# Attention on one core: the order of VectorE's operations within a step

**Profile.** How to read it: one execution, slowest core, us unless ns; L and a number is a source line. 1 busy time by engine, 2 the same in 40 slices (tenths; PEclk the granted TensorE clock), 3 DMA queues, 4 the chain that set the end, 5 groups by cost and what they waited for, 6 DMA issues and landing times. The chain is left out here.

```text
span 1541.3 us, 27801 instructions
## 1 busy us (share of the span) xinstructions
PE 1289.2 (84%) x8732; PEld 1133.9 (74%) x8732; DVE 1048.6 (68%) x2092; ACT 853.4 (55%) x1875; POOL 705.8 (46%) x718
## 2 busy tenths in 40 slices
PE   4899899899899899999999996132298899999966
PEld 3798788798798798898887895121055799999954
DVE  3777777777777777777777774800022799999946
ACT  3565666555665565665655553400011799999932
POOL 3443533433534434434334200277600688888850
PEclk9999999999999999999999995565579899999978
DMA  6320131010321100322100000042200888888868
GB/s 218 96 71 1 55 117 41 21 63 1 90 82 52 43 29 1 112 61 75 39 1 1 1 1 31 32 103 103 93 0 2 256 264 258 261 261 261 257 207 264
DMA packets 100291, 151.26 MB, mean 98 GB/s; under 512 B 10410, under 2 KB 73038, under 8 KB 100196
## 3 DMA queue, kind: packets, MB, share of 16 engines
q1 hardware_dynamic: 89156, 124.75, 27.0%
q0 software_dynamic: 11040, 25.30, 4.8%
HBM read 92.51 MB, written 62.46 MB: 101 GB/s over the span
## 5 line engine op out<-in xcount | busy, mean ns | idle before, releaser
L484 DVE TENSOR_REDUCE neg_max<-scores 128x1 f32<-128x256 f32 (+7 forms) x256 | 192.9, 754 | 179.5 <-PE scores L596 179.3
L402 ACT ACTIVATE pt_hi<-pt 128x512 fp32r<-128x512 f32 (+3 forms) x384 | 174.6, 490 | 243.2 <-PE pt L605 241.2
L452 DVE TENSOR_TENSOR pt_lo<-pt,pt_hi 128x512 fp32r<-128x512 f32 (+3 forms) x384 | 201.7, 553 | 24.9 <-ACT pt_hi L402 19.1
L524 PE MATMUL o_ps<-pt_hi,v_hi 128*128 128x256 f32 (+1 forms) x640 | 194.9, 304 | 26.9 <-DVE o_lo L460 26.4
L375 ACT ACTIVATE probs<-scores,neg_max 128x256 f32<-128x256 f32 (+7 forms) x256 | 190.1, 742 | 30.0 <-DVE neg_max L484 29.4
L336 POOL TENSOR_TENSOR turned<-taken,cos 128x512 f32<-128x512 f32 x80 | 107.7, 1346 | 170.2 <-ACT taken L385 170.0
L525 PE MATMUL o_ps<-pt_lo,v_hi 128*128 128x256 f32 (+1 forms) x640 | 180.8, 283 | 0.0
L526 PE MATMUL o_ps<-pt_hi,v_lo 128*128 128x256 f32 (+1 forms) x640 | 180.2, 282 | 0.0
L605 PE MATMUL pt<-ident,probs 128*128 128x128 f32 x1152 | 170.0, 275 | 10.2 <-ACT probs L375 7.3
L339 POOL TENSOR_TENSOR turned<-turned,turn_sin 128x512 f32<-128x512 f32 x80 | 102.5, 1281 | 132.5 <-DVE turn_sin L493 132.5
L328 POOL TENSOR_TENSOR q_lo<-turned,q_hi 128x512 fp32r<-128x512 f32 x64 | 82.7, 1293 | 174.4 <-ACT q_hi L412 174.4
(11 more groups left out here) (186 smaller groups left out, 3661.0 us busy)
## 6 DMA issues: line engine op xcount, KB each, us to landing
rows_dram<-empty SPq DMA_DIRECT2D x32, 919.1 KB
up_raw<-in_up SPq DMA_DIRECT2D x69, 368.0 KB
x_in<-rows_dram SPq DMA_DIRECT2D x68, 258.0 KB
parts<-results_dram SPq DMA_DIRECT2D x16, 768.0 KB, 9.7
down_raw<-in_down SPq DMA_DIRECT2D x69, 128.0 KB
down_raw<-in_down_tail SPq DMA_DIRECT2D x69, 112.0 KB
w_raw<-in_w SPq DMA_DIRECT2D x8, 768.0 KB, 8.5
x_raw<-in_xT SPq DMA_DIRECT2D x8, 512.0 KB, 4.8
```

What stands on the lines that cost most here:

```text
L402: nc.scalar.activation(pt_hi[m // 2 % 2][:, a:z, P * (m % 2):P * (m % 2) + P], pt_ps[c % 2][:, 0:P * (z - a)].rearrange("p (k q) -> p k q" ...
L452: nc.vector.tensor_tensor(pt_lo[m // 2 % 2][part], pt_ps[c % 2][:, 0:P * (z - a)].rearrange("p (k q) -> p k q", q=P), pt_hi[m // 2 % 2][pa ...
L484: nc.vector.tensor_reduce(neg_max[:, n % 4:n % 4 + 1], scores_ps[n % 2][:, score_cols(n)], AX.X, ALU.max, negate=True).then_inc(max_made, 1)
L524: nc.tensor.matmul(out, lh, rh, start=first, stop=False)
```

**Timings so far.**

| what | value |
|---|---|
| time, median of 3 | 1542.96 us |
| profiled execution, its time / its span | 1543.29 us / 1541.3 us |
| PE busy, share of the span | 1289.2 us, 84% |
| DVE busy | 1048.6 us, 68% |
| ACT busy | 853.4 us, 55% |
| window 200 to 400 us: PE / DVE / ACT busy | 190.34 / 149.76 / 118.11 us of 200 |
| same window, granted TensorE clock | 0.98 |
| window 600 to 800 us: PE / DVE / ACT busy | 188.59 / 152.33 / 121.10 us of 200 |
| low parts of the probabilities on DVE (L452) | 384 of 553 ns, 201.7 us |
| residual's additions on DVE (L477) | 256 of 477 ns, 111.2 us |

**Task.**

```python
q = (hidden_states @ Wq.T).reshape(b, s, NH, HD)
k = (hidden_states @ Wk.T).reshape(b, s, NKV, HD)
v = (hidden_states @ Wv.T).reshape(b, s, NKV, HD)
...
scores = jnp.einsum('bqhd,bkhd->bhqk', q, k) * scale
scores = jnp.where(causal[None, None], scores, jnp.finfo(scores.dtype).min)
attn = jax.nn.softmax(scores, axis=-1)
out = jnp.einsum('bhqk,bkhd->bqhd', attn, v).reshape(b, s, NH * HD)
return out @ Wo.T
...
x = _layernorm(x + _L0_attn_ref(x, ...), axis=-1)
```

**Patch.** In a step of the attention, DVE's reciprocals and residual additions are issued ahead of the low parts of probabilities and output, where they stood behind them. The operations, their number, their waits and the semaphores are the same. The other engines' programs are the same.

```diff
--- before.py
+++ after.py
@@ -442,23 +442,6 @@
 
             def body(k, first, last):
                 for n in range(FIRST, FIRST + STEPS):
-                    m = n - 3
-                    if runs(m, STEPS, first, last):
-
-                        for i, (a, z) in enumerate(chunks(m)):
-                            c = chunks_before(m) + i
-                            part = (slice(None), slice(a, z), slice(P * (m % 2), P * (m % 2) + P))
-                            dve.wait_ge(pt_hi_made, now(k, CHUNKS, c + 1))
-                            nc.vector.tensor_tensor(pt_lo[m // 2 % 2][part],
-                                                    pt_ps[c % 2][:, 0:P * (z - a)].rearrange("p (k q) -> p k q", q=P),
-                                                    pt_hi[m // 2 % 2][part].bitcast(F32), ALU.subtract).then_inc(pt_split, 1)
-                    j = (n - 6) // 2
-                    if n % 2 == 0 and runs(j, PAIRS, first, last):
-
-                        part = (slice(None), slice(256 * (j % 2), 256 * (j % 2) + 256))
-                        dve.wait_ge(o_hi_made, now(k, PAIRS, j + 1))
-                        nc.vector.tensor_tensor(o_lo[j // 2 % 2][part], o_ps[:, 0:256], o_hi[j // 2 % 2][part].bitcast(F32),
-                                                ALU.subtract).then_inc(o_split, 1)
                     q = (n - 5) // 4
                     if n % 4 == 1 and runs(q, QUADS, first, last):
                         dve.wait_ge(exped, now(k, STEPS, 4 * q + 4))
@@ -478,6 +461,23 @@
                                                                  scalar=row_inv[:, col:col + 1], in1=row,
                                                                  op0=ALU.mult, op1=ALU.add)
                         ins.then_inc(resid_added, 1)
+                    m = n - 3
+                    if runs(m, STEPS, first, last):
+
+                        for i, (a, z) in enumerate(chunks(m)):
+                            c = chunks_before(m) + i
+                            part = (slice(None), slice(a, z), slice(P * (m % 2), P * (m % 2) + P))
+                            dve.wait_ge(pt_hi_made, now(k, CHUNKS, c + 1))
+                            nc.vector.tensor_tensor(pt_lo[m // 2 % 2][part],
+                                                    pt_ps[c % 2][:, 0:P * (z - a)].rearrange("p (k q) -> p k q", q=P),
+                                                    pt_hi[m // 2 % 2][part].bitcast(F32), ALU.subtract).then_inc(pt_split, 1)
+                    j = (n - 6) // 2
+                    if n % 2 == 0 and runs(j, PAIRS, first, last):
+
+                        part = (slice(None), slice(256 * (j % 2), 256 * (j % 2) + 256))
+                        dve.wait_ge(o_hi_made, now(k, PAIRS, j + 1))
+                        nc.vector.tensor_tensor(o_lo[j // 2 % 2][part], o_ps[:, 0:256], o_hi[j // 2 % 2][part].bitcast(F32),
+                                                ALU.subtract).then_inc(o_split, 1)
                     if runs(n, STEPS, first, last):
 
                         dve.wait_ge(scored, now(k, STEPS, n + 1))
```

**After the run.** Run time went up by 5.8%.

The changed kernel took 1631.31 us, the median of 8 executions (1629.37 to 1633.53), against 1541.43 us for the kernel before (8 executions, 1538.51 to 1543.57): a ratio of 1.0584, 95% interval 1.0572 to 1.0596, or 89.9 us slower. The profiled executions are 84.4 us apart (spans 1541.3 and 1625.7 us). The last transpose of the attention starts at 921.8 us before and at 1005.6 us after, 83.8 us later, so what the profiles show was lost in the attention.

A forecast was written before the change was run, and what follows sets the result against it. PE was taken to set the attention's pace, busy about 95%, waiting mostly for DVE. Losses of 64 and 25 us made 89; nearly all of 34 us given back left 52, hence 1595 us, 8 times in 10 between 1560 and 1630.

The forecast's parts named there:

- The direction: Whole kernel: slower by over 0.3%, chance 0.92; within 0.3% 0.04, faster by over 0.3% 0.04.
- the second additions: Attention steps with n % 4 = 2: PE's output matmul waits about 1.0 us in each of 64 quads (four steps), 64 us.
- The first additions: Attention steps with n % 4 = 1: transposes wait for late pt_lo, 1.4 us in 8 quads, 0.6 in 24, 25 us.
- the 34 us given back: Attention: DVE catches up while PE waits, so nearly all of PE's 34 us of old waits offsets the 89 us loss.
- The rival: Attention: PE really waits for additions, low parts have slack, 11.9 us mostly vanish: 1533 us; faster by over 0.3%, chance 0.04.

**Why the prediction was wrong.**

The main cause of the 89.9 us: the additions to the residual wait for the end of PE's projection, and DVE works in program order, so the low parts, whose inputs were mostly ready, now start only behind that projection and the additions. PE needs them within a step (n is the number of the step, and four steps make one head), and its waits for the low parts of output and probabilities rose from 26.4 and 2.3 us in the attention to 56.0 and 38.4 us. That these reorderings are the cause was shown by making the change in one kind of step at a time: with the first additions of each head ahead the kernel took 18.4 us more, with the second alone 62.5 us more. Both together took 89.9 us more.

- **The direction, and the second additions: right.** The forecast was about 1.0 us in each of 64 groups of four steps, 64 us. The steps with the second additions (n % 4 = 2) grew by 61.9 us in all, or 66.4 us without the stretches of low clock. The one that the forecast was read from, with narrow scores and one chunk, went from 3.33 to 4.33 us, and its output matmul waited 1.22 us for the output's low part, 0.22 us before. Others grew by 0.35 us (3.98 to 4.33), 0.94 us (4.71 to 5.65) or 2.06 us (3.59 to 5.65). That one place stood for the average of them all is luck.
- **The first additions: right in size.** Forecast were 1.4 us in 8 steps and an estimated 0.6 us in 24 others, 25 us. They grew by 1.37 us (3.11 to 4.48), in 7 steps, and by 0.68 us (3.81 to 4.49), in 24, and all steps of this kind (n % 4 = 1) by 21.4 us with what was given back. With the change in these steps alone the kernel took 18.4 us more.
- **The step that failed: the 34 us given back.** The prediction took a gross loss of 89 us and subtracted PE's old waits for DVE, 22.2 us for the output's low part and 11.9 us for the additions, as if a waiting PE would let DVE catch up. Given back were 3.7 us: the wait for the additions fell from 13.6 to 9.9 us over the attention. At full clock the steps lost an estimated 92.4 us gross and 88.7 us net, where the prediction had 89 and 52. The forecast of 1595 us was therefore 36 us too low, and its range, 1560 to 1630 us, missed the time by 1.3 us. The subtraction has a slip too: 89 less 34 is 55, not 52, which moves the forecast by only 3 us.
- **Why nothing more was given back.** The old waits for the output's low part are in steps with n % 4 = 0, and they are the same to a tenth of a microsecond in all six kernels, 22.3 or 22.4 us. At the place below the trace shows why: they don't come from a DVE that lags behind. DVE stood idle until PE had finished the step's scores, and then made the row maxima, two products with the sine and the low parts that PE waits for, one right behind the other. In the kernel before and in the one after it reads, for DVE:

```profile
733.16 0.69 DVE L484 TENSOR_REDUCE neg_max<-scores 128x1 f32<-128x512 f32 x1 [2.04 <-PE scores L596]
733.88 0.96 DVE L492 TENSOR_TENSOR turn_sin<-taken,sin 64x512 f32<-64x512 f32 x1
...
734.86 0.68 DVE L493 TENSOR_TENSOR turn_sin<-taken,sin 64x512 f32<-64x512 f32 x1
...
735.58 0.42 DVE L452 TENSOR_TENSOR pt_lo<-pt,pt_hi 128x256 fp32r<-128x256 f32 x1
...
735.92 0.42 DVE L460 TENSOR_TENSOR o_lo<-o_ps,o_hi 128x256 fp32r<-128x256 f32 x1
```

```profile
800.10 0.69 DVE L484 TENSOR_REDUCE neg_max<-scores 128x1 f32<-128x512 f32 x1 [2.68 <-PE scores L596]
800.83 0.96 DVE L492 TENSOR_TENSOR turn_sin<-taken,sin 64x512 f32<-64x512 f32 x1
801.80 0.69 DVE L493 TENSOR_TENSOR turn_sin<-taken,sin 64x512 f32<-64x512 f32 x1
802.51 0.42 DVE L471 TENSOR_TENSOR pt_lo<-pt,pt_hi 128x256 fp32r<-128x256 f32 x1
802.86 0.42 DVE L479 TENSOR_TENSOR o_lo<-o_ps,o_hi 128x256 fp32r<-128x256 f32 x1
```

  and for PE behind it, before and after:

```profile
736.48 0.36 PE L524 MATMUL o_ps<-pt_hi,v_hi 128*128 128x256 f32 x1 [1.32 <-DVE o_lo L460]
```

```profile
803.42 0.35 PE L524 MATMUL o_ps<-pt_hi,v_hi 128*128 128x256 f32 x1 [1.32 <-DVE o_lo L479]
```

  The order and the distances are those of before, to within 0.02 us, and the wait is 1.32 us in both. A pause of PE ahead of it delays the scores, and with them the whole chain: DVE idles longer in front of it, 2.68 instead of 2.04 us. That every old wait of this kind has such a chain was not read place by place; that none of them moved is in the 22.3 or 22.4 us.
- **Why the additions gave back so little.** PE waited for them in 8 steps, 1.70 us each before and 1.23 to 1.24 us after. Gone is the low part that stood ahead of them on DVE. What is left stands behind a product with the sine that takes 1.68 us here, where the one of the chain above takes 0.68 us, and this stayed ahead of the additions in both orders. After, first DVE, then PE:

```profile
791.23 1.68 DVE L493 TENSOR_TENSOR turn_sin<-taken,sin 64x512 f32<-64x512 f32 x1
792.94 0.18 DVE L449 RECIPROCAL row_inv<-row_sum 128x4 f32<-128x4 f32 x1
793.03 0.85 DVE L460 SCALAR_TENSOR_TENSOR resid<-proj_ps,row_inv,resid 128x256 f32<-128x256 f32 x2
```

```profile
793.93 0.38 PE L524 MATMUL proj_ps<-wo_hi,o_hi 128*128 128x256 f32 x1 [1.23 <-DVE resid L460]
```

- **The rival, a faster time of 1533 us because the additions were what PE really waited for, fell:** of that wait, 13.6 us over the attention, 3.7 us were given back, and in most steps the low parts had too little slack.
- **What the chain consists of** was shown by cutting each addition from 256 columns to one in both orders. The distance between the orders fell from 82.2 to 42.5 us of attention (from 88.7 to 40.0 us without the low clock): about half of the loss is the time of the additions' columns, the rest is that the low parts begin only behind the projection and two additions of one column.
- **What stays open:** the medians of the time are 89.9 us apart and the profiled executions 84.4 us. The profiles have a difference of the size of the other 5.5 us: stretches of low clock cost the attention an estimated 8.7 us in the profiled execution before and 3.1 us in the one after. Without them the steps lost 88.7 us, with them 83.3 us. How many such stretches the other executions had isn't shown, nor what brings them about, so that they make up the whole difference is not shown either.

**What to carry to other kernels.**

On an engine that works in program order, put an operation behind those whose inputs are ready sooner and whose readers come sooner: ask of each operation not only who waits for it, but what it waits for itself, since everything behind it inherits that wait. When a change adds waits, subtract an old wait only after its chain has been followed back: if the chain starts at the waiting engine itself, a pause of that engine moves the start too and gives nothing back. The length of each step of a periodic pipeline, before against after, gives the loss step by step and shows at once which old waits did not move. It also shows a stretch of low clock, as one step that differs from its like in the same run, which a mean of 0.99 hides.

**What the runs showed of the hardware.**

An addition on DVE with 1 column from PSUM has a profiled duration of 213 ns (cut kernel with the order of after) and one with 256 columns of 479 ns (kernel after), so a column costs (479 - 213) / 255 = 1.04 ns. DVE's next operation starts before that duration ends: behind the second addition of a pair the low part starts 126 ns after the start of a one-column addition and 391 ns after that of a full one (medians of 126 pairs in the same two kernels). These distances, and not the durations, are what an addition adds to a chain on DVE: two of them made 0.26 and 0.80 us above.

The Trainium skill (VectorE: DVE Perf Modes, The TRN2 errata) gives 120 + columns in cycles of 0.96 GHz for an operation from PSUM to SBUF, by which an estimate is 126 ns for 1 column and 392 ns for 256. The distances between starts in these traces agree to 1 ns, and the profiled durations are 87 ns longer.
